# Attention softmax on two engines: bit-step powers on VectorE, and a third take of scores in every third head

### What does this kernel compute?

```python
x = x + 0.5 * ffn(layernorm(x))
# in the attention, b=1, h=16, s=2048, hd=8
attn = jnp.einsum('bhqd,bhkd->bhqk', query, key) / scale
attn = jax.nn.softmax(attn, axis=-1)
out = jnp.einsum('bhqk,bhkd->bhqd', attn, value)
x = x + (out.transpose(0, 2, 1, 3).reshape(b, s, d_model) @ Wo_w + Wo_b)
x = x + 0.5 * ffn(layernorm(x))
```

### Which lines change?

VectorE's power of two changes its steps. The copy out of PSUM now multiplies the score by 2^23 and writes it as an integer. One bitwise step cuts out the mantissa as a number from 1 to 2, another makes the exponent's bits a factor, and five steps of a polynomial follow: seven steps instead of eight, two with one input and five with two (before: two and six). In the middle head of each body (heads 1, 4, 7, 10 and 13) VectorE also takes take 25, the second half of key tile 12. It is copied after the first powers of that head and goes through the same seven steps at 1,024 columns. The values group of tile 12 is split: the half that ScalarE still makes stays in its place, and the half of VectorE is multiplied after take 2 of the next head, ahead of that head's first group. The transpose of such a head follows the next head's first copy, and its division the second copy.

The core of the diff (the counting of semaphores by the new `Plan` is cut):

```diff
+THIRD_HEADS, KB = (1,), 12
+THIRD_TAKE = KB * NC // TAKE + 1
+REST3, LATE3 = "rest of the third take's tile", "third take"
+LATE_TAKE = 2
...
+STEPS = 7
...
+        self.values = sorted([(r, LATE3, (r + 1) * HEAD_TAKES + LATE_TAKE) for r in thirds]
+                             + [(r, REST3 if r in thirds and g == KB else g, r * HEAD_TAKES + at) for r in range(heads) for g, at in ORDER],
+                             key=lambda v: v[2])
...
+        self.takes = [DVE_TAKES + ((THIRD_TAKE,) if r in thirds else ()) for r in range(heads)]
...
-LEAD = -0.001327647129073739
-HORNER = (-753.2122192382812, 522.0867309570312, -180.93753051757812, 41.80864715576172, -7.287735462188721)
+LEAD = 0.0009387882796936597
+HORNER = (265.387801, 188.410593, 57.4330457, 20.582235, -0.212264274)
+MANTISSA, ONE = 0x007FFFFF, 0x3F800000
+EXPONENT, BIAS = 0x7F800000, 0x40000000
+ULP = 2.0 ** 23
+LOWEST = -128.0
...
+        U3, M3, EV3 = U[:, 0:TAKE * CH], M[:, 0:TAKE * CH], M[:, TAKE * CH:]
...
+            if g == REST3:
+                return [(KB, 0), (KB, 1)]
+            if g == LATE3:
+                return [(KB, 2), (KB, 3)]
...
+                if group == LATE3:
+                    pe.wait_ge(pow_step, n * THREE.steps[-1] + (p.steps[r] + 2 * STEPS))
...
+                    elif group == LATE3:
+                        weights, powers = vslot[:, r, NT + 2, :], EV3[:, (c_ - 2) * CH:(c_ - 1) * CH]
...
-                nc.vector.tensor_scalar(U[:, k * TAKE * CH:(k + 1) * TAKE * CH], PS[:, b:b + TAKE, :].rearrange("p b n -> p (b n)"),
-                                        LOWEST, None, ALU.max).then_inc(score_copied, 1)
+            def copy_scores(n, r, k, to):
+                p = plan(n)
+                t = r * HEAD_TAKES + p.takes[r][k]
+                dve.wait_ge(score, n * (SLOTS * HEAD_TAKES) + (t + 1))
                 b = TAKE * (t % BUFS)
-                nc.vector.tensor_scalar(U[:, k * TAKE * CH:(k + 1) * TAKE * CH], PS[:, b:b + TAKE, :].rearrange("p b n -> p (b n)"),
-                                        LOWEST, None, ALU.max).then_inc(score_copied, 1)
-            def powers(h):
-                def step(k, inst):
+                nc.vector.tensor_scalar(to.bitcast(I32), PS[:, b:b + TAKE, :].rearrange("p b n -> p (b n)"),
+                                        ULP, LOWEST * ULP, ALU.mult, ALU.max).then_inc(score_copied, 1)
+            def powers(n, r, k, U, M, EV):
+                p = plan(n)
+                first = n * THREE.steps[-1] + (p.steps[r] + (k - 1) * STEPS)
+                def step(i, inst):
                     inst.then_inc(pow_step, 1)
-                    dve.wait_ge(pow_step, h * STEPS + k)
-                dve.wait_ge(score_copied, h * 2 + 2)
-                step(1, nc.vector.tensor_scalar(POW, U, MAGIC, None, ALU.add))
-                step(2, nc.vector.scalar_tensor_tensor(U, POW, -MAGIC, U, ALU.add, ALU.subtract))
-                step(3, nc.vector.tensor_scalar(POW.bitcast(I32), POW, EXP_BIAS - MAGIC, 2.0 ** 23, ALU.add, ALU.mult))
-                step(4, nc.vector.scalar_tensor_tensor(EV, U, HORNER[4], U, ALU.add, ALU.mult))
-                for k in (3, 2, 1):
-                    step(8 - k, nc.vector.scalar_tensor_tensor(EV, EV, HORNER[k], U, ALU.add, ALU.mult))
-                nc.vector.scalar_tensor_tensor(EV, EV, HORNER[0], POW, ALU.add, ALU.mult).then_inc(pow_step, 1)
-                dve.wait_ge(pv, (h + 1) * NT)
-                if not (isinstance(h, int) and h == 0):
-                    dve.wait_ge(o_norm, 2 * h)
+                    dve.wait_ge(pow_step, first + i)
+                dve.wait_ge(score_copied, n * THREE.copies[-1] + (p.copies[r] + k + 1))
+                step(1, nc.vector.tensor_scalar(M.bitcast(I32), U.bitcast(I32), MANTISSA, ONE, ALU.bitwise_and, ALU.bitwise_or))
+                step(2, nc.vector.tensor_scalar(U.bitcast(I32), U.bitcast(I32), EXPONENT, BIAS, ALU.bitwise_and, ALU.bitwise_xor))
+                step(3, nc.vector.scalar_tensor_tensor(EV, M, HORNER[4], M, ALU.add, ALU.mult))
+                for i in (3, 2, 1):
+                    step(7 - i, nc.vector.scalar_tensor_tensor(EV, EV, HORNER[i], M, ALU.add, ALU.mult))
+                nc.vector.scalar_tensor_tensor(EV, EV, HORNER[0], U, ALU.add, ALU.mult).then_inc(pow_step, 1)
...
+            def head(n, r, first=False, values=True):
+                half, p = TAKE * CH, plan(n)
+                third = len(p.takes[r]) > 2
+                late = r > 0 and r - 1 in THIRD_HEADS
+                def rest():
+                    divide(*before(n, r))
                     if values:
-                        head_values(h - 1 + SLOTS, (r - 1) % SLOTS)
-                copy_scores(h, r, 1)
-                powers(h)
+                        m, q = before(n, r)
+                        head_values(m + 1, q)
+                if not first and not late:
+                    finish(*before(n, r))
+                if not first:
+                    dve.wait_ge(pow_step, n * THREE.steps[-1] + p.steps[r])
+                copy_scores(n, r, 0, U[:, 0:half])
+                if late:
+                    finish(*before(n, r))
+                if not first:
+                    reciprocals(*before(n, r))
+                if not first and not late:
+                    rest()
+                copy_scores(n, r, 1, U[:, half:])
+                if late and not third:
+                    rest()
+                powers(n, r, 1, U, M, EV)
+                if third:
+                    dve.wait_ge(pow_step, n * THREE.steps[-1] + (p.steps[r] + STEPS))
+                    copy_scores(n, r, 2, U3)
+                    if late:
+                        rest()
+                    powers(n, r, 2, U3, M3, EV3)
```

More of the change, by code:

```diff
@@ L97, with __init__, mine @@
 REST, OWN = "rest of the two tiles", "VectorE's"
+THIRD_HEADS, KB = (1,), 12
+THIRD_TAKE = KB * NC // TAKE + 1
+REST3, LATE3 = "rest of the third take's tile", "third take"
+LATE_TAKE = 2
 ORDER = [(0, 2), (1, 5), (REST, 8), (4, 9), (5, 11), (6, 14), (7, 15), (8, 17), (9, 19), (10, 21), (11, 23), (12, 25),
          (OWN, 26), (13, 28), (14, 30), (15, 31)]
-GROUPS = [g for g, _ in ORDER]
+STEPS = 7
+class Plan:
+    def __init__(self, heads, thirds):
+        self.heads = heads
+        self.values = sorted([(r, LATE3, (r + 1) * HEAD_TAKES + LATE_TAKE) for r in thirds]
+                             + [(r, REST3 if r in thirds and g == KB else g, r * HEAD_TAKES + at) for r in range(heads) for g, at in ORDER],
+                             key=lambda v: v[2])
+        self.groups = len(self.values)
+        self.complete = [max(i for i, v in enumerate(self.values) if v[0] == r) + 1 for r in range(heads)]
+        self.takes = [DVE_TAKES + ((THIRD_TAKE,) if r in thirds else ()) for r in range(heads)]
+        self.copies = [sum(len(t) for t in self.takes[:r]) for r in range(heads + 1)]
+        self.steps = [sum((len(t) - 1) * STEPS for t in self.takes[:r]) for r in range(heads + 1)]
+        self.scalar = [(r * len(ACT_TAKES) + i, r * HEAD_TAKES + t) for r in range(heads) for i, t in enumerate(ACT_TAKES)
+                       if t not in self.takes[r]]
+    def mine(self, r):
+        return [i for i, v in enumerate(self.values) if v[0] == r]
+THREE, LAST = Plan(SLOTS, THIRD_HEADS), Plan(1, ())
 LOG2E = float(np.float32(1.0 / np.log(2.0)))
 LN2 = float(np.log(2.0))
-LEAD = -0.001327647129073739
-HORNER = (-753.2122192382812, 522.0867309570312, -180.93753051757812, 41.80864715576172, -7.287735462188721)
-EXP_BIAS = 127.0
-MAGIC = 1.5 * 2.0 ** 23 + EXP_BIAS
-LOWEST = 1.0 - EXP_BIAS
+LEAD = 0.0009387882796936597
[4 more added lines that the diff above has]
+LOWEST = -128.0
 AW = {n: i for i, n in enumerate(["ct", "uq", "qr", "qrs", "uk", "kr", "krs", "uv", "wo"])}
@@ L277, in macaron_block @@
         kslot = sb("kslot", [P, SLOTS, T], F32)
-        vslot = sb("vslot", [P, SLOTS, NT + 2, 32], F32)
+        vslot = sb("vslot", [P, SLOTS, NT + 3, 32], F32)
         square_b = sb("square_b", [P, 2, CH], BF16)
@@ L294, in macaron_block @@
         AT = XNT
-        U, POW, EV = cosT[:, :], sinT[:, :], XNT[:, :]
+        U, M, EV = cosT[:, :], sinT[:, :], XNT[:, :]
+        U3, M3, EV3 = U[:, 0:TAKE * CH], M[:, 0:TAKE * CH], M[:, TAKE * CH:]
         PS = ctx.enter_context(nc.psum_tensor("PS", [P, 8, CH], F32))
@@ L1368, in macaron_block, with plan, taken_by @@
         V_BANK = (BUFS * TAKE, BUFS * TAKE + 1, BUFS * TAKE)
-        def taken_by(t):
-            done = (score_copied, DVE_TAKES) if t % HEAD_TAKES in DVE_TAKES else (exped, ACT_TAKES)
-            return done[0], len(done[1]), t // HEAD_TAKES * len(done[1]) + done[1].index(t % HEAD_TAKES) + 1
+        def plan(n):
+            return LAST if isinstance(n, int) and n == H // SLOTS else THREE
+        def taken_by(p, t):
+            r, th = divmod(t, HEAD_TAKES)
+            if th in p.takes[r]:
+                return score_copied, THREE.copies[-1], p.copies[r] + p.takes[r].index(th) + 1
```

(147 more changed lines are left out.)

### What did one profiled run look like?

How to read it: one execution, slowest core, us unless ns; L and a number is a source line. 1 busy time by engine, 2 the same in 40 slices (tenths; PEclk the granted TensorE clock), 3 DMA queues, 4 the chain that set the end, 5 groups by cost and what they waited for, 6 DMA issues and landing times.

```text
span 758.4 us, 15180 instructions
## 1 busy us (share of the span) xinstructions
PE 724.7 (96%) x5157; PEld 360.3 (48%) x5158; DVE 445.5 (59%) x614; ACT 623.2 (82%) x892; POOL 204.7 (27%) x196
## 2 busy tenths in 40 slices
PE   8899998989999999999999999999999998999986
PEld 5599987432222222222222222222222226699975
DVE  5622222875696587587578578569569567522212
ACT  6588860547999999999999999999999996488840
POOL 6477772450000000000000000000000001577771
PEclk9999998998999999999999999999999999999999
DMA  9333314153101001001001101101100001111115
GB/s 299 113 94 116 101 50 130 37 163 113 61 19 44 28 16 44 31 13 42 33 10 42 35 8 41 39 6 40 42 0 0 1 1 57 32 51 49 46 50 179
DMA packets 24948, 43.19 MB, mean 57 GB/s; under 512 B 4474, under 2 KB 16222, under 8 KB 23944
## 3 DMA queue, kind: packets, MB, share of 16 engines
q1 hardware_dynamic: 19144, 31.24, 12.7%
q0 software_dynamic: 4608, 8.93, 3.6%
q10 hardware_dynamic: 1152, 2.46, 0.9%
HBM read 30.74 MB, written 12.32 MB: 57 GB/s over the span
## 4 chain that ended last, share of the span: by engine, by line
PE 70%; ACT 10%; issue 7%; DMA 4%; DVE 4%; POOL 4%; ACTq 1%; SPq 1%; POOLq 0%; DVEq 0%
PE PS L1435 27%; PE PS L1408 19%; PE PS L760 12%; ACT shared L1481 8%; PE PS L769 6%; PE PS L601 2%; POOL y_dram L894 2%; DMA shared<-y_dram 1%; DMA y_dram<-shared,idx 1%; POOL shared L1213 1%; PE PS L752 1%; PE PS L540 1%; POOL shared L1211 1%; PE PS L726 1%; DMA cst<-const 1%
## 5 line engine op out<-in xcount | busy, mean ns | idle before, releaser
L1481 ACT ACTIVATE shared<-PS 128x1024 f32<-128x1024 f32 x480 | 443.7, 1108 | 9.9 <-PE PS L1408 9.1
L1435 PE MATMUL PS<-shared,vslot 128*32 128x512 f32 x1920 | 255.5, 604 | 0.1
L1408 PE MATMUL PS<-qslot,kslot 64*128 64x512 f32 x1024 | 205.3, 464 | 7.4 <-ACT shared L1481 5.1
L1408 PEld LDWEIGHTS PS<-qslot,kslot 64*128 64x128 f32 x1024 | 86.7, 185 | 249.2 <-ACT shared L1481 239.9
L1730 POOL TENSOR_TENSOR X<-X,bo_rows 128x128 f32<-128x128 f32 x16 | 29.8, 1861 | 413.0 <-PE PS L1408 413.0
L1529 DVE SCALAR_TENSOR_TENSOR XNT<-XNT,cosT 128x2048 f32<-128x2048 f32 x48 | 112.2, 2338 | 1.6
L760 PE MATMUL PS<-xgT,wcur 128*128 128x128 f32 x864 | 109.5, 277 | 1.9 <-ACT xgT L811 1.9
L868 DVE TENSOR_TENSOR hidT<-PS,sg 128x384 f32<-128x384 f32 x72 | 40.1, 558 | 116.5 <-PE PS L760 65.0
L760 PEld LDWEIGHTS PS<-xgT,wcur 128*128 128x128 f32 x864 | 101.9, 191 | 3.0 <-issue 3.0
L887 POOL DMA_INDIRECT shared<-xn_dram,idx x72 | 69.5, 965 | 46.1 <-DVE idx L683 24.8
L1538 DVE STREAM_TRANSPOSE sg<-PS 128x512 f32<-128x512 f32 x16 | 11.5, 717 | 115.9 <-PE PS L1435 115.9
(11 more groups left out here) (181 smaller groups left out, 514.7 us busy)
## 6 DMA issues: line engine op xcount, KB each, us to landing
kslot<-k_dram SPq DMA_DIRECT2D x30, 256.0 KB
shared<-y_dram SPq DMA_DIRECT2D x16, 256.0 KB, 5.6
qslot<-q_dram SPq DMA_DIRECT2D x31, 128.0 KB
xn_dram<-XN ACTq DMA_DIRECT2D x4, 512.0 KB, 5.2
k_dram<-shared SPq DMA_DIRECT2D x4, 512.0 KB, 3.0
q_dram<-shared SPq DMA_DIRECT2D x8, 256.0 KB, 2.8
Wgu<-in_L_ffn_Wg SPq DMA_DIRECT2D x1, 1584.0 KB, 9.9
Wgu<-in_L_ffn_Wu SPq DMA_DIRECT2D x1, 1584.0 KB, 13.6
```

The costliest lines, as they stand in the source:

```text
L1408: last = nc.tensor.matmul(PS[:, TAKE * (t % BUFS) + j, :], kslot[rows, r, kt * P:(kt + 1) * P].bitcast(F32R), qslot[rows, r, c_ // RG * CH ...
L1435: last = nc.tensor.matmul(PS[32 * c_:32 * c_ + 32, V_BANK[r], :], weights, powers, start=(at == 0), stop=(at == NT - 1))
L1481: nc.scalar.activation(EXP[:, u:u + TAKE, :], PS[:, b:b + TAKE, :], ACT.Exp, scale=LN2).then_inc(exped, 1)
```

### What were the times without the change?

| | before |
|---|---|
| median of 3 runs | 758.68 us (757.12 to 761.99) |
| profiled execution, its time | 760.56 us |
| its span in the profile | 758.4 us |
| busy in the span: TensorE (PE) | 724.7 us (96%) |
| ScalarE (ACT) | 623.2 us (82%) |
| VectorE (DVE) | 445.5 us (59%) |
| busy between 400 and 500 us (attention): PE | 98.73 us |
| ACT | 99.33 us |
| DVE | 74.94 us |

### What happened to the run time?

Run time stayed within half a per cent, up by 0.4%.

| | before | after |
|---|---|---|
| median | 758.71 us (20 runs, 756.82 to 762.36) | 761.46 us (20 runs, 759.83 to 765.66) |
| ratio after/before | | 1.004, 95% interval 1.0027 to 1.0054 |
| profiled execution, its time / span | 760.56 / 758.4 us | 759.83 / 757.8 us |
| one body of the loop (three heads) | 83.65 us | 84.18 us |

The change makes the kernel slower by 2.75 us between the medians. The two profiled executions alone would not show it: the one of before lies 1.85 us above its kernel's median, the one of after is the fastest of its twenty. The loop shows it. A body is 0.53 us longer, and five bodies make 2.65 us.

What follows compares the result with a forecast made beforehand. The prediction took the attention to be bound by ScalarE's exponentials. From 758.7 us it took 4.6 us saved there and added 2.0 us of TensorE stalls, about 756; it forecast 755.9 us, range 753.6 to 759.5.

Steps and rivals of the forecast that it cites:

- VectorE can carry the work: On VectorE: powers take about 14.1 us instead of 16.4; take 25's late values are ready about 1.5 us before TensorE asks.
- half-size steps: On VectorE: the seven steps for take 25, about 7.3 us by halving the rows, besides a copy of 1.22 us.
- The feared way to be slower: On VectorE: bitwise steps take 2.3 us, take 25's values come 3.5 us late, five stalls of about 2 us; 763 us.
- The shorter polynomial alone gives nothing: On VectorE: fewer steps alone save no time, since it already waits 7.3 us a head before its transposes.
- ScalarE is the bound, so 5 x 0.924 = 4.6 us can leave: On ScalarE in the attention: five fewer exponentials of 0.924 us each take at most 4.6 us off the path.
- TensorE's 26.6 us a head against ScalarE's 28: In the attention: TensorE's scores and values groups need 26.6 us a head where nothing holds them, ScalarE's 30 exponentials about 28.
- TensorE gives back 0.4 us for each third take, 2 us: At the next head's start: the extra values group stalls about 0.4 us for each take moved to VectorE, 2 us in all.

### Why was the prediction wrong?

The main cause: handing a take (take 25, the second half of key tile 12) from ScalarE to VectorE saves ScalarE 0.90 us in each body of three heads, but TensorE, which feeds both, has no room at the two places that the change touches, and the split of tile 12's values group gives it a group more: the late group, VectorE's half, multiplied directly ahead of the next head's first group. The change lost 0.53 us a body (83.65 to 84.18 us), 2.65 us over five bodies; the medians went from 758.71 to 761.46 us. With the late group cut from 512 to 32 columns and all else kept, the body fell to 83.40 us; with both halves of tile 12 and the group of tile 11 ahead of them cut, to about 82.7 us and 753.64 us in all.

The prediction was 755.9 us, a gain of 2.8 us; it forecast the wrong sign. Its steps, one by one:

- **VectorE can carry the work: right.** The bitwise steps took 1,225 and 1,227 ns for 2,048 columns, the copy 1.22 us; VectorE waited 0.18 us for the scores of take 25, and the late powers were ready 1.17 us before TensorE used them (about 1.5 us was forecast). The half-size steps, put at 7.3 us where halving the rows gives 7.05, took 7.5 us. The feared way to be slower, bitwise steps at the 2.3 us of two-input steps, did not happen. The Trainium skill, "VectorE: DVE Perf Modes", section "Mode 2×_2P — use both read ports for one tensor", says that the faster mode is open to operations whose second operand is no tensor; the trace agrees for these integer steps, 1.23 against 2.34 us for the steps with two tensors.
- **The shorter polynomial alone gives nothing: right.** With the bit steps and no third take the kernel took 758.49 us, ratio 0.9993 (0.9976 to 1.0009).
- **"ScalarE is the bound, so 5 x 0.924 = 4.6 us can leave": the term was mis-sized.** It was called an upper bound, but all of it went into the sum. The 0.924 us is a mean of recorded busy time, which holds part of the waits; the pace from start to start is 0.90 us. When ScalarE jumps over take 25, it wants take 27's scores one take sooner. TensorE's group of tile 11 (1.0 us) stands in front of them: 0.44 us lost. The groups behind it run TensorE without a pause to the head's end: 0.22 us more at take 30. The prediction set TensorE's 26.6 us a head against ScalarE's 28 and saw room; by an estimate from the same rows and the pace of 0.9035 us, the middle head's 29 takes need 26.2 us, less than TensorE's 26.6. Without the late group's time, what was left was 83.65 - 83.40 = 0.25 us a body, 1.3 us instead of 4.6. Cutting the half group of tile 12 that ScalarE's powers feed took the wait at take 30 away, and cutting the group of tile 11 too took the one at take 27.
- **"TensorE gives back 0.4 us for each third take, 2 us": half of the measured.** The mechanism was right and named in its place: the extra group ahead of the next head's first group. The prediction set about 2 us of groups against two takes, 1.85 us, in ScalarE's hand; these differ by 0.15 us, and what makes up the rest of its 0.4 us it doesn't say. In the trace the two groups run for 1.84 us (1.00 us the first group, so 0.84 us the late one, just under the 0.85 to 1.0 us that were forecast for it) and take 6 starts another 0.54 us behind them. When TensorE set off on the groups, ScalarE was already 0.5 us into the first of its two takes, so it had 1.3 us in hand. 1.84 + 0.54 - 1.31 = 1.07 us of wait, of which 0.27 us was there before. So the size of the group was right, and what failed is the time in hand: two whole takes were counted, and no time is named for the scores to arrive. There was next to no slack to take the new group: the added 0.80 us is nearly all of its 0.84 us. Cut to 32 columns, the group gave 0.78 us a body back, 3.9 us in all against the 2.0 of the sum.

With the measured terms the sum is -1.3 + 3.9 = +2.6 us. It must come out so, since both terms are differences of the same three bodies; what confirms it is the 2.75 us between the medians.

A rival of mine fell as well: that TensorE is short of time over the whole head. In the kernel before, with 15 of 16 values groups at half their columns, a body was 83.37 us instead of 83.65. TensorE's busy time in the window from 400 to 483.3 us fell from 82.36 to 71.58 us and the body hardly moved, so the 99% of busy time did not make TensorE the bound in the kernel before. The Trainium skill, "Perfetto Trace Analysis", section "Identifying the Most-Contended Engine", warns that matmul busy time is not a good measure of how near to its limit TensorE is; this run agrees. TensorE's limit in the changed kernel is local, and it isn't one spot alone: with the late group one take later, no longer directly ahead of the first group, the kernel took 763.74 us, ratio 1.0082 (1.0049 to 1.0115). It is the order of its groups and scores around each take that ScalarE skips.

What stays open: why ScalarE loses 0.2 to 0.5 us at a head's take 6 also where no late group stands ahead of it. In the kernel of before with half of its values columns, take 6 came 0.44 us late behind the head's first group, the one left whole, and take 5 another 0.23 us late, after TensorE had waited 0.41 us for a free score buffer. No run cut that group alone or added a buffer.

### What carries over to other kernels?

Two engines that share work from a common producer: moving a piece from one to the other lets the relieved one ask sooner, and the saved time is worth only what the producer can advance at just that place; read its order there, start by start, before multiplying the saved instruction by its count. When a small group of matmuls is added, put it against what the consumer still has in hand at that moment, the rest of the running instruction and not its full length, and add the time until the next scores arrive. Where the consumer already waits, even 0.16 us, don't count on slack for added work: here 0.80 of the 0.84 us of the late group showed.

### What did the runs show of the hardware?

Half a values group costs TensorE about as much as a whole one. Four matmuls in two strips of 32 output rows are recorded with 1.05 us, eight in four strips with 1.06 us, and the next scores begin 0.98 and 1.00 us after their start: the strips run beside each other. The Trainium skill, "TensorEngine Tiling (Array Packing)", section "Key Properties", says that different tiles of the array can execute in parallel; the trace agrees with those numbers. Leaving out columns did shorten a group: in the kernel before with 256 columns instead of 512, eight matmuls are recorded with 0.64 us.

The recorded length of a ScalarE instruction is not fixed. In the changed kernel, between 469 and 480 us, the same exponential of 1,024 columns (minimum, median and maximum in ns):

```profile
L1545 ACT ACTIVATE shared<-PS x12: 1020/1136/1188, 468.2 to 479.1; 128x1024 f32<-128x1024 f32 x12
```

It is short right after a wait (1.02 us at take 27) and grows while takes follow each other at 0.90 us (up to 1.19 us here). So the idle time of a page understates a wait (0.95 us idle were 1.07 us lost), and busy time divided by the count, 0.924 us here, is not the engine's pace.
